# Routing by one search over masked slots, with tile starts from matrix products and ScalarE making half of the tile patterns

### What does this kernel compute?

```python
logits = x @ gate_w.T                          # [T, 64]
scores = softmax(logits)
topk_w, topk_ids = top_k(scores, 6)
topk_w = topk_w / (sum(topk_w) + 1e-20)
comb[t, topk_ids] = topk_w
gu = einsum('th,efh->tef', x, w_gate_up); g, u = gu[..., :176], gu[..., 176:]
routed = einsum('tef,ehf->th', silu(g) * u * comb[:, :, None], w_down)
shared = (silu(sg) * su) @ ws_down.T           # sgu = x @ ws_gate_up.T
out = routed + shared
```

### What was edited?

**Selection.** MAX8 runs on the exponentials themselves. The last two of the eight maxima are overwritten with -2, `match_replace` puts -1 where one of the six stands, and a comparison with zero is the mask. Weights are exponential times mask over the sum of the six plus 1e-20 of the total; a row of x now carries all 64 of them (`ROW` = 320 floats), written by one product on GpSimd.

**Tiles.** TensorE counts with the mask as weights, so that experts lie on partitions; VectorE rounds up to tiles; one product with a triangle gives the cumulated tiles, and two more add each expert's first slot (a triangle of 128s) to the running counts, which are formed in place by 24 wide products. The owner of each tile is turned by TensorE too, not through DRAM. A count below one is raised to one.

**Slots.** The slot plus one, times the mask, leaves six nonzero numbers per token; sixteen MAX8 find them all, and one split serves all six.

**Patterns and order.** `at_tile` is made by GpSimd for k = 0, 2, 4 and by ScalarE for k = 1, 3, 5, as relu(1 - |tile - i|). The first three `turn_back` stand between the last pieces of the shared expert.

**Experts.** `wd` comes padded from DRAM (96 x 2 rows of 256), so its memset is gone and the loads wait for nothing; `take_share` compares 64 numbers; the four additions of `shared` stand behind tiles 151, 153, 155 and 157.

```diff
             dve.wait_ge(exps_done, 1)
-            dve.tensor_reduce(row[:, :, :], exps[:, :, :], AX_X, ALU.add)
...
-            dve.tensor_tensor(scores[:, :, :], exps[:, :, :], row2[:, :, :].to_broadcast(full), ALU.mult)
+            for i in range(NTT):
+                dve.max(top[:, i, :], exps[:, i, :])
+            mul(0, 0)
...
+            dve.tensor_reduce(chosen_total[:, :, :], top[:, :, 0:TOP], AX_X, ALU.add)
+            dve.memset(top[:, :, TOP:8], -2.0)
             for i in range(NTT):
-                dve.max(top[:, i, :], scores[:, i, :])
+                dve.match_replace(left[:, i, :], top[:, i, :], exps[:, i, :], -1.0)
+            dve.tensor_scalar(mask_bf[:, :, :], left[:, :, :], 0.0, None, ALU.is_lt).then_inc(mask_done, 1)
             mul(0, 1)
             mul(0, 2)
+            dve.tensor_reduce(total[:, :, :], exps[:, :, :], AX_X, ALU.add)
+            dve.scalar_tensor_tensor(out=chosen[:, :, :], in0=left[:, :, :], scalar=0.0, in1=exps[:, :, :],
+                                     op0=ALU.is_lt, op1=ALU.mult)
...
+            dve.reciprocal(row2[:, :, :], row[:, :, :]).then_inc(weights_done, 1)
+            dve.wait_ge(counted, 1)
+            dve.tensor_scalar(count[:, :], ps_count, 1.0, float(P - 1), ALU.max, ALU.add)
+            dve.tensor_scalar(tiles_i[:, :], count[:, :], P.bit_length() - 1, None, ALU.logical_shift_right)
+            dve.tensor_copy(tiles[:, :], tiles_i[:, :]).then_inc(tiles_known, 1)
+            dve.wait_ge(placed, 1)
+            dve.tensor_copy(until[:, :], ps_until).then_inc(until_read, 1)
+            dve.scalar_tensor_tensor(out=slot[:, :, :], in0=slots, scalar=1.0, in1=mask_bf[:, :, :],
+                                     op0=ALU.add, op1=ALU.mult)
+            for i in range(NTT):
+                dve.max(top_slot[:, i, :], slot[:, i, :])
...
+            pool.wait_ge(weights_done, 1)
+            pool.tensor_tensor(rows[:, :, D:ROW], chosen[:, :, :], row2[:, :, :].to_broadcast(full), ALU.mult)\
+                .then_inc(rows_set, 1)
+            pool.wait_ge(split_done, 1)
...
+            def mark_tiles(k, h):                       # ScalarE
+                for i in range(half):
+                    ins = act.activation(distance[h][:, i, :], iota_a[:, :], ACT.Abs,
+                                         bias=tile_neg[:, h * half + i, k:k + 1])
+                act.activation(at_tile[:, k, h * half:(h + 1) * half, :], distance[h][:, :, :], ACT.Relu,
+                               bias=one[:, :], scale=-1.0).then_inc(tiles_set, 1)
...
             for m in range(nm):                         # TensorE
                 gate_up(0, m)
+            count()
+            count_before()
+            add_starts()
             gate_up(1, 0)
+            pe.wait_ge(until_read, 1)
             down(0)
             gate_up(1, 1)
             gate_up(1, 2)
             gate_up(2, 0)
-            count_before()
             down(1)
             gate_up(2, 1)
+            turn_owner()
             gate_up(2, 2)
             gate_up(3, 0)
             down(2)
+            turn_back(0)
             gate_up(3, 1)
+            turn_back(1)
             gate_up(3, 2)
+            turn_back(2)
             down(3)
-            for k in range(TOP):
+            for k in range(3, TOP):
                 turn_back(k)
...
-                else:
-                    sp.wait_ge(pads_set, 1)
-                sp.dma_start(wd[0:FEP, z, :, :], w2[e].rearrange("(p k) d -> p k d", k=2)).then_inc(weights_loaded[z], 16)
+                sp.dma_start(wd[:, z, :, :], w2[e].rearrange("(p k) d -> p k d", k=2)).then_inc(weights_loaded[z], 16)
...
-            dve.memset(wd[64:FPAD, :, :, :], 0.0).then_inc(pads_set, 1)
+            loop(dve, body, lambda u: add_shared((u - LAST) // 2) if LAST <= u < NTILE and (u - LAST) % 2 == 0 else None)
```

312 lines of the change are left out of this document (143 added, 169 removed).

### What did one profiled run look like?

One profiled execution on the slowest core, in us unless ns is written; L12 is line 12 of the kernel. 1 busy time (PEld: TensorE's weight loads), 2 busy tenths in 40 slices (PEclk: granted clock), 3 DMA queues, 4 the chain that ended last, 5 costly groups with the idle time before them and its releaser, 6 DMA issues. The chain is left out here.

```text
span 1433.8 us, 21660 instructions
## 1 busy us (share of the span) xinstructions
PE 1258.0 (88%) x6348; PEld 885.3 (62%) x6348; DVE 792.2 (55%) x2106; ACT 431.5 (30%) x843; POOL 506.3 (35%) x606
## 2 busy tenths in 40 slices
PE   5789988988899999967999979749999999999940
PEld 3455555656788888844555556436777777777730
DVE  6568777724534343364545447984555555555546
ACT  2225544555423232222334421101222222222200
POOL 6013342333100000021200000966777777777720
PEclk9969999999999999989899989868999999999975
DMA  7888755401000000038443012027666666643329
GB/s 278 235 184 128 104 86 83 75 4 49 8 0 1 1 1 1 1 111 285 117 114 102 19 33 64 3 71 240 187 196 196 196 179 195 206 142 84 55 89 322
DMA packets 106751, 159.25 MB, mean 111 GB/s; under 512 B 24135, under 2 KB 56891, under 8 KB 106656
## 3 DMA queue, kind: packets, MB, share of 16 engines
q1 hardware_dynamic: 78720, 110.64, 29.8%
q0 software_dynamic: 15264, 34.78, 9.1%
q10 hardware_dynamic: 12672, 12.58, 2.7%
HBM read 117.55 MB, written 48.30 MB: 116 GB/s over the span
## 5 line engine op out<-in xcount | busy, mean ns | idle before, releaser
L1801 PE MATMUL experts_ps_gu<-experts_wgu,experts_xt 128*128 x636 | 228.4, 482 | 3.0 <-SPq L1762 1.6
L921 DVE TENSOR_REDUCE att_mx<-att_ps 128x1 f32<-128x512 f32 (+3 forms) x240 | 151.8, 652 | 90.3 <-PE att_ps L721 53.4
L721 PE MATMUL att_ps<-stacks_ks,stacks_qs 96*128 96x512 f32 (+4 forms) x384 | 157.2, 477 | 29.5 <-PEq L165 16.1
L1931 POOL DMA_INDIRECT y_parts<-experts_y,moe_target x159 | 161.7, 1017 | 59.5 <-issue 36.9
L1925 POOL DMA_INDIRECT experts_x<-x_rows,moe_source x159 | 157.2, 989 | 58.6 <-issue 45.5
L1848 ACT ACTIVATE experts_xt<-experts_ps_x 128x256 f32<-128x256 f32 x159 | 61.1, 384 | 346.5 <-PE experts_ps_x L1790 344.5
L1821 PE MATMUL experts_ps_y<-experts_wd,experts_ht 96*128 x636 | 163.9, 380 | 0.0
L857 ACT ACTIVATE att_pt<-att_ps 128x1024 f32<-128x1024 f32 (+3 forms) x160 | 121.8, 764 | 134.6 <-PE att_ps L743 134.0
L1801 PEld LDWEIGHTS experts_ps_gu<-experts_wgu,experts_xt 128*128 128x128 f32 x636 | 109.3, 191 | 69.9 <-issue 36.8
L1879 DVE COPY experts_ht<-experts_ps_h 96x256 f32<-96x256 f32 x159 | 66.9, 421 | 131.2 <-PE experts_ps_h L1811 131.2
L721 PEld LDWEIGHTS att_ps<-stacks_ks,stacks_qs 96*128 96x128 f32 (+1 forms) x384 | 80.2, 214 | 81.6 <-issue 43.5
(11 more groups left out here) (217 smaller groups left out, 2249.1 us busy)
## 6 DMA issues: line engine op xcount, KB each, us to landing
experts_wgu<-L_ffn_w_gate_up SPq DMA_DIRECT2D x64, 352.0 KB
stacks_qs<-q_parts SPq DMA_DIRECT2D x112, 128.0 KB, 3.5
stacks_ks<-k_parts SPq DMA_DIRECT2D x112, 128.0 KB, 5.2
combine_got<-y_parts ACTq DMA_DIRECT2D x24, 512.0 KB, 9.6
experts_wd<-L_ffn_w_down SPq DMA_DIRECT2D x64, 176.0 KB
v<-stacks_values SPq DMA_DIRECT2D x4, 1024.0 KB, 6.5
stacks_vs<-v SPq DMA_DIRECT2D x16, 256.0 KB, 6.1
dense_words<-codes SPq DMA_DIRECT2D x3, 1024.0 KB, 10.3
```

What stands on the lines that cost most here:

```text
L721: ins = pe.matmul(out, qs[a][z][0:rows_a, h, i * P:(i + 1) * P], ks[a][z][0:rows_a, h, 0:width(i)], start=a == 0, stop=a == last_part and ...
L921: dve.tensor_reduce(mx[:, hs[0]:hs[-1] + 1, i], ps_1[:, (u.n * ng + g) % 2, 0:len(hs) * width(i)] .rearrange("p (h w) -> p h w", h=len(hs) ...
L1801: ins = pe.matmul(ps_gu[:, u.bank, 0:2 * FE], xt[:, u.bank, k, :], at_place(wgu, u, k), start=k == 0, stop=k == KD - 1)
L1931: pool.indirect_dma_start(out=parts_dram[:, :], out_offset=bass.IndirectOffsetOnAxis(ap=target[:, n:n + 1], axis=0), in_=y[n % L][:, :], i ...
```

### How fast was the old version?

| what | us |
| --- | --- |
| median of 3 runs (lowest to highest) | 1438.24 (1436.84 to 1441.55) |
| the profiled execution / its span | 1435.55 / 1433.8 |
| busy in the span: PE, DVE, ACT, POOL | 1258.0, 792.2, 431.5, 506.3 |
| routing, first to last instruction | 840.0 to 954.1 |
| experts, first gather to last scatter | 955.2 to 1381.7 |
| combine | to 1433.8 |

### What was predicted before the run?

VectorE was taken to bound routing and TensorE the expert stage. Routing -19.2, start -2.5 and tail +0.9 sum to -20.8 us: span 1433.8 to 1413.0, forecast 1417.4 from the median, range 1411 to 1428.

### What happened to the run time?

Faster: a run takes 1.4% less time than it did.

The change takes the median from 1438.68 to 1417.93 us (four executions each); the ratio is 0.9856, with a 95% interval of 0.9817 to 0.9896. A second comparison with five executions of the changed kernel gave 1415.96 us and 0.9858 (0.9837 to 0.9880). The forecast was 1417.4.

A forecast was written before the change was run, and what follows sets the result against it.

The forecast's parts named there:

- The place and the kind of gain: Routing stage: VectorE sets it before, TensorE's fixed work afterwards; routing ends at 934.9 instead of 954.11, 19.2 us less.
- Mask: Routing, exponentials to mask: 7.2 us, mask at 863.3, with sixteen match-and-replace priced at 3.2 us from the index search.
- Count and prefix: Routing, behind the mask: TensorE's 40 products with 10,750 columns take 5.2 us, to 868.5.
- The held shift: Routing, making `tiles`: VectorE's shift waits until GpSimd's row-weight product is done, `tiles` ready about 870.4; 2.0 us back if not held.
- TensorE's fixed work: Routing after the starts: `gate_up`, `down`, `turn_back` and owners take 59.3 us, to 930.3, if nothing makes TensorE wait.
- the folds: End of routing: folds of slots 3 to 5 and last operations take 4.4 us, from 930.5 to 934.9.
- What hides: Routing beside TensorE: VectorE's 29 us, GpSimd's 37.2 us of patterns and ScalarE's 3.3 us half slots cost nothing.
- Start of the expert stage: Expert stage's first tile: without the memset's wait it comes 2.5 us earlier, between 0 and 3.5.
- Tail: End of expert stage: moved `shared` additions delay last copies and scatters, +0.9 us, between 0 and 2.2.
- the late mask with a fallen clock: Rival in routing: match-and-replace costs double (+3.2) and TensorE's clock falls (+3.2), giving 1424 us; chance 0.20.
- The gather's queue: Rival in the expert stage: wider gathers cost by bytes, GpSimd's queue becomes the bound, +24.2 us, 1441.6; chance 0.05.
- ScalarE was slow: Rival in routing: half a slot takes 4.4 us, last `down` waits 2 us, first gain low, 1421.5; chance 0.05.

The follow-up runs named there:

- the experiment: Changed kernel with, for the held shift, GpSimd's product waiting for `tiles` (0.9812 of before); for the split, ScalarE's tile patterns back on VectorE and GpSimd (0.9860).
- the old start: Changed kernel with the `wd` memset, its waits and the four `shared` additions back at the expert stage's start; ratio 0.9856 to the kernel before.
- the double replace: Changed kernel with the sixteen match-and-replace done twice, same result, so the mask comes later; routing 85.35 us against 81.69, ratio 0.9858 to the kernel before.

### Why was the prediction right, point by point?

- **The place and the kind of gain**: right. 19.96 us come from routing, 19.2 were forecast, and the bound moved from VectorE to TensorE as it said.
- **Mask**: forecast 863.3, read by TensorE at 863.60 in the time of the trace before. The unseen match-and-replace took 0.21 us, with one every 0.19; the price from the index search was right.
- **Count and prefix**: 5.2 forecast, 4.84 measured (866.84 to 871.68).
- **The held shift**: forecast 2.0 us from the earlier trace rows, 1.59 by the experiment. The mechanism is shown; the product takes 1.90 us here, not 2.36. The Trainium skill, page "SBUF — State Buffer", section "Who interferes with whom", says that of a VectorE operation in one of its two-port modes and a GpSimd operation whichever is issued first holds the shared ports for its whole length, and the other is blocked. The shift, which began 0.05 us behind the product and took 1.92 us for 0.22, agrees; that it ran in such a mode no run shows.
- **TensorE's fixed work**: 59.3 forecast, 59.06 measured (873.76 to 932.82), without a gap and at a clock of 1.00. With the folds, 4.57 against 4.4, routing ends at 934.15 in the time of the trace before; 934.9 was forecast.
- **What hides**: GpSimd's 48 patterns took 32.98 us (37.2 forecast). Half a slot on ScalarE took 3.93 us where 3.3 was taken: the size was wrong, in the direction of the rival, and at one place VectorE waited 2.80 us for a SiLU behind it. TensorE did not notice. That the split was not needed at all is what the experiment adds. The rows of ScalarE for one half, and of VectorE where it waited:

```profile
884.91 2.64 ACT L1419 ACTIVATE route_distance<-route_iota_a,route_tile_neg 128x159 f16<-128x159 f16 x8
887.58 1.35 ACT L1423 ACTIVATE route_at_tile<-route_distance,route_one 128x1272 f16<-128x1272 f16 x1
...
909.35 0.69 DVE L1572 TENSOR_TENSOR route_inner<-route_gs,route_ps_u 128x512 f32<-128x512 f32 x1 [2.80 <-ACT route_gs L1400]
```

- **Start of the expert stage**: the step that failed. Forecast -2.5, on the ground that the memset alone held TensorE; measured -1.26 and -0.65, and only 0.5 on the mean against the old start in the changed kernel. The working let the first tile begin when the weights are there and put the meeting of x's gather with the loads only into the bound. In the rows, x is what comes last: it lands 5.6 us after its issue instead of 3.7, because eight loads of later experts are issued before it is there. The memset that held the loads back had also let the gather through: 3.0 us from issue to landing in the kernel before, 3.1 with the old start. The low bound of 0 was nearer than the 2.5 that was taken.
- **Tail**: +0.9 forecast as 0.5 for copies behind the last addition and 0.4 for the scatters; measured 0.73 from the last `gate_up` on. Both are in the rows, but they lie beside each other and do not add up. A scatter beside an addition takes 1.71 us for 0.98, so the row of 1.97, by which the prediction went, was the right guide. The +0.97 and +0.24 of the table also contain what the middle of the stage varies by.
- **Not in the sum**: in the first profile the clock rose two tiles earlier (-3.68) and routing began 3.24 us later. Neither is the change's: the second profile has +0.08 and +0.49. The forecast from the median of the runs held; that the profiled run came to 1413.3 where 1413.0 was written is partly two accidents of opposite sign. Part of the closeness of the sum is luck too: routing gave 0.8 us more than forecast and the start 1.2 to 1.9 less.
- **Rivals**: the late mask with a fallen clock did not come, and brought about by the double replace it costs 3.3 us up to the last pattern and not 6.4, since the shift behind GpSimd's product hides the slower counting. The gather's queue did not come, since 1792 bytes a row cost what 1280 do. ScalarE was slow by more than half of the way to its bound and cost nothing; the time that the prediction gives for this rival adds up to 1417.4 + 2.0 + 2.5 = 1421.9, not 1421.5.

What stays open: why one tile or three run at half clock at the start of the stage when TensorE has stood, with the same work ahead; why the tiles from the fifth on take some 0.8 us more in all, spread evenly over them, in some profiles than in others; and why routing begins anywhere from 851.7 to 857.6 us with the same code ahead of it.

### What carries over to other kernels?

When one engine sets a stage and the next one has a fixed amount of work behind it, the gain is the time at which that second engine can start its fixed work; spreading what is left over more engines buys nothing once it is hidden. Where the first step of a stage needs two things, remove the wait for one only after asking when the other arrives, and whether the freed one delays it: a burst of loads issued at once is paid by the small transfer that is needed first. One profile is not enough for terms of 1 to 4 us: the stretches that code cannot have touched tell how much a stretch scatters. A stretch that is cut where the code differs tells more than a long one: from the last `gate_up` to the last scatter the profiles agree to 0.01 us, where the stretch from the fifth `gate_up` on hides the same 0.73 in a spread of 0.8.

### What did the runs show of the hardware?

- A VectorE shift of 64x128 integers between SBUF tiles takes 0.22 us alone and 1.92 beside a GpSimd product of 128x1024, all of which it waits out.
- A gather of 128 rows holds GpSimd for 976 ns on the mean with rows of 1280 and of 1792 bytes alike. It lands 3.0 to 3.6 us after its issue where only the loads of the first expert, or none, are under way, and 5.2 to 6.2 us after it where ten loads are issued before it lands.
- A scatter of 128 rows holds GpSimd for 0.98 us alone and 1.71 beside a VectorE addition of 128x1024 float32 numbers.
- A stop of TensorE of 4.15 us was followed by half clock in the products behind it, and the clock was back 4 us after the restart at 869.99; after stops of 9.3 to 12.4 us one tile or three ran at half clock, after 3.37 us one, after 1.05 us none.
- ScalarE: eight operations on 159 float16 elements took 2.64 us, one every 0.33, and one on 1272 elements 1.35.
